# Expert loops: weights and biases of a block in one packed transfer, to a ring of eight, with the expert number read by SyncE alone

### Which function is being tuned?

```python
# L0: 24 experts, top 2, hidden width 512 (x: 4096 tokens x 128)
h = gelu(einsum('bsd,edf->besf', x, w1) + b1)
y = einsum('besf,efd->besd', h, w2) + b2
out = einsum('bse,besd->bsd', combine, y) + x       # combine: the two gates of a token, else 0

# L2: 8 experts and a fallback, top 2, hidden width 512, at most CAP = 320 tokens an expert
h = gelu(xf[idx] @ W1[e] + b1[e])
y = y.at[idx].add((h @ W2[e] + b2[e]) * w_e[idx])    # overflowing tokens: the fallback expert

# L3: 8 experts, top 1, hidden width 256, no biases
he = gelu(einsum('end,edh->enh', xe, expert_w1))
ye = einsum('enh,ehd->end', he, expert_w2)           # times the gate, then a layer norm
```

### What was edited?

W1, W2 and the biases of an expert are laid out on the host as one array of 128 rows (`pack`): per row W1 (512 numbers, 256 in the third layer), W2 rearranged (as many), and in the first two layers 4 numbers of the first bias and the second bias repeated over the rows (128). A row is 1156 numbers (4624 bytes), or 512 (2048 bytes) in the third layer. Each block loads its expert's array in one transfer into a ring of eight; a slot is loaded again when the second bias of the block eight before has been added (`yb_ready`), where W1's slot was before released by the first product (`u_psum`) of the block four before. SyncE alone reads the expert number, one read per block where it read four at a time; the other engines address the ring by fixed slots. The preloads of W2 and the biases in `norm` are gone. The loops are unrolled by eight instead of four, and the block loops run outside the scope that holds `XN`.

```diff
@@ -1283,7 +1283,7 @@
                     st_.link(dve.tensor_copy(token_of[:], tab[:]))
                     st_.close()
 
-        def sparse_experts(E, K, FC, w1, kept, W2, B1, b2s, w2_loaded, g, token_of, copy_of, expert_of, blocks, Y):
+        def sparse_experts(E, K, FC, pack, kept, g, token_of, copy_of, expert_of, blocks, Y):
 
 
             with ExitStack() as c2:
@@ -1291,31 +1291,30 @@
                     return hold(c2, n, shape)
                 F = FC * P
                 N = blocks
+                biased = pack.shape[2] > 2 * F
                 with ExitStack() as c3:
                     def sb3(n, shape):
                         return hold(c3, n, shape)
-                    xb, yb, W1 = sb3("xb", [P, 4, P]), sb3("yb", [P, 4, P]), sb3("W1", [P, 4, F])
+                    xb, yb = sb3("xb", [P, 4, P]), sb3("yb", [P, 4, P])
+                    We = sb3("We", [P, 8, pack.shape[2]])
                     xT, hT = sb3("xT", [P, 2, P]), sb3("hT", [P, 2, F])
-                    w1_loaded = [sig(f"ct_loaded{j}", len(range(j, N, 4))) for j in range(4)]
+                    w_loaded = [sig(f"vl_loaded{j}", len(range(j, N, 8))) for j in range(8)]
                     gathered = [sig(f"gathered{j}", len(range(j, N, 4))) for j in range(4)]
                     scattered = [sig(f"scattered{j}", len(range(j, N, 4))) for j in range(4)]
                     x_turned, xT_ready, u_psum = (sig(n, N) for n in ("x_turned", "xT_ready", "u_psum"))
                     h_ready, yb_psum, yb_ready = (sig(n, N) for n in ("h_ready", "yb_psum", "yb_ready"))
                     block = c3.enter_context(nc.Block())
-                    first, drain = 2, 6
+                    U, drain = 8, 4
 
                     def run(eng, stages):
 
-                        for x in range(4 * first):
-                            stages(x, x % 4, x // 4, lambda b: 0 <= b < N)
-                        with eng.Fori(first, N // 4) as i:
-                            for r_ in range(4):
-                                stages(i * 4 + r_, r_, i, lambda b: True)
-                        for x in range(N // 4 * 4, N + drain):
-                            stages(x, x % 4, x // 4, lambda b: 0 <= b < N)
-
-                    def expert(eng, b):
-                        return eng.value_load(expert_of[0:1, bass.ds(b, 1)], min_val=0, max_val=E - 1)
+                        for x in range(U):
+                            stages(x, x, 0, lambda b: 0 <= b < N)
+                        with eng.Fori(1, N // U) as i:
+                            for r_ in range(U):
+                                stages(i * U + r_, r_, i, lambda b: True)
+                        for x in range(N // U * U, N + drain):
+                            stages(x, x % U, x // U, lambda b: 0 <= b < N)
 
                     @block.gpsimd
                     def _(pool):
@@ -1338,101 +1337,76 @@
 
                     @block.sync
                     def _(sp):
-                        expert_at = {}
-
                         def stages(x, r_, i, ok):
-                            if r_ == 0:
-                                for n in range(4):
-                                    if ok(x + n):
-                                        expert_at[n] = expert(sp, x + n)
                             if ok(x):
-
-                                sp.wait_ge(*u_psum(x - 3))
-                                sp.dma_start(W1[:, r_, :], w1[bass.ds(expert_at[r_], 1)].rearrange("e p f -> p (e f)"))\
-                                    .then_inc(w1_loaded[r_].sem, 16)
+                                e = sp.value_load(expert_of[0:1, bass.ds(x, 1)], min_val=0, max_val=E - 1)
+
+                                sp.wait_ge(*yb_ready(x - 7))
+                                sp.dma_start(We[:, r_, :], pack[bass.ds(e, 1)].rearrange("e p f -> p (e f)"))\
+                                    .then_inc(w_loaded[r_].sem, 16)
                         run(sp, stages)
 
                     @block.tensor
                     def _(pe):
-
-                        pe.wait_ge(*w2_loaded)
-                        second_of = {}
-
                         def stages(x, r_, i, ok):
-                            if r_ == 0 and ok(x - 2):
-                                second_of[0] = expert(pe, x - 2)
                             b, q = x, r_ % 2
                             if ok(b):
-                                pe.wait_ge(*gathered[r_](i + 1))
+                                pe.wait_ge(*gathered[r_ % 4](i * 2 + r_ // 4 + 1))
 
                                 pe.wait_ge(*xT_ready(b - 1))
-                                pe.transpose(B[q][:, 0:P], xb[:, r_, :], ident).then_inc(x_turned.sem, 1)
-                            b, q = x - 1, (r_ - 1) % 2
+                                pe.transpose(B[q][:, 0:P], xb[:, r_ % 4, :], ident).then_inc(x_turned.sem, 1)
+                            b, q, j = x - 1, (r_ - 1) % 2, (r_ - 1) % 8
                             if ok(b):
-                                pe.wait_ge(*w1_loaded[(r_ - 1) % 4]((i if r_ else i - 1) + 1))
+                                pe.wait_ge(*w_loaded[j]((i if r_ else i - 1) + 1))
                                 pe.wait_ge(*xT_ready(b + 1))
                                 pe.wait_ge(*h_ready(b - 1))
                                 for c in range(FC):
-                                    ins = pe.matmul(B[2 + q][:, c * P:(c + 1) * P],
-                                                    W1[:, (r_ - 1) % 4, c * P:(c + 1) * P],
+                                    ins = pe.matmul(B[2 + q][:, c * P:(c + 1) * P], We[:, j, c * P:(c + 1) * P],
                                                     xT[:, q, :], start=True, stop=True)
                                 ins.then_inc(u_psum.sem, 1)
-                            if r_ < 3 and ok(x - 1):
-                                second_of[r_ + 1] = expert(pe, x - 1)
-                            b, q = x - 2, r_ % 2
+                            b, q, j = x - 2, r_ % 2, (r_ - 2) % 8
                             if ok(b):
-                                e = second_of[r_]
                                 pe.wait_ge(*h_ready(b + 1))
                                 pe.wait_ge(*yb_ready(b - 1))
-                                pe.sem_inc(sig.sems["pe_passed"], 1)
                                 for c in range(FC):
                                     ins = pe.matmul(B[6 + q][:, 0:P], hT[:, q, c * P:(c + 1) * P],
-                                                    W2[:, bass.ds(e, 1), c, :].rearrange("p e n -> p (e n)"),
-                                                    start=(c == 0), stop=(c == FC - 1))
+                                                    We[:, j, F + c * P:F + (c + 1) * P], start=(c == 0), stop=(c == FC - 1))
                                 ins.then_inc(yb_psum.sem, 1)
                         run(pe, stages)
 
                     @block.scalar
                     def _(act):
-                        act.wait_ge(*w2_loaded)
-
                         def stages(x, r_, i, ok):
-                            b, q = x - 1, (r_ - 1) % 2
+                            b, q, j = x - 1, (r_ - 1) % 2, (r_ - 1) % 8
                             if ok(b):
-                                e = expert(act, b)
                                 act.wait_ge(*u_psum(b + 1))
 
                                 act.wait_ge(*yb_psum(b - 1))
-                                act.sem_inc(sig.sems["act_passed"], 1)
                                 for c in range(FC):
                                     ins = act.activation(hT[:, q, c * P:(c + 1) * P], B[2 + q][:, c * P:(c + 1) * P], ACT.Gelu,
-                                                         bias=B1[:, bass.ds(e, 1), c])
+                                                         bias=We[:, j, 2 * F + c:2 * F + c + 1] if biased else v("zero"))
                                 ins.then_inc(h_ready.sem, 1)
                         run(act, stages)
 
                     @block.vector
                     def _(dve):
-                        dve.wait_ge(*w2_loaded)
-
                         def stages(x, r_, i, ok):
                             b, q = x, r_ % 2
                             if ok(b):
                                 dve.wait_ge(*x_turned(b + 1))
                                 dve.wait_ge(*u_psum(b - 1))
                                 dve.tensor_copy(xT[:, q, :], B[q][:, 0:P]).then_inc(xT_ready.sem, 1)
-                            b, q, j = x - 2, r_ % 2, (r_ - 2) % 4
+                            b, q, j = x - 2, r_ % 2, (r_ - 2) % 8
                             if ok(b):
-                                e = expert(dve, b) if b2s is not None else None
                                 dve.wait_ge(*yb_psum(b + 1))
 
                                 if not isinstance(b, int) or b >= 4:
-                                    dve.wait_ge(*scattered[j](i if r_ >= 2 else i - 1))
-                                if b2s is None:
```

(54 more changed lines are left out.)

### What does the profiler show before the change?

How to read it: one execution, slowest core, us unless ns; L and a number is a source line. 1 busy time by engine, 2 the same in 40 slices (tenths; PEclk the granted TensorE clock), 3 DMA queues, 4 the chain that set the end, 5 groups by cost and what they waited for, 6 DMA issues and landing times. The chain is left out here.

```text
span 3980.8 us, 103005 instructions
## 1 busy us (share of the span) xinstructions
PE 2877.7 (72%) x27576; PEld 2251.2 (57%) x27577; DVE 2642.2 (66%) x9070; ACT 1652.5 (42%) x5099; POOL 1510.7 (38%) x1417
## 2 busy tenths in 40 slices
PE   5862488389999788527999993147849999967662
PEld 3642477357777577414777772047727777746552
DVE  5976611378888755674888885862158888869734
ACT  1121044257777522213777775303417666621111
POOL 1520067335555300131555550006615555525252
PEclk9985599789999899768999996558969999979766
DMA  2001154311111000200232220014533434400122
GB/s 77 0 0 57 45 145 142 106 34 32 34 32 32 19 1 0 100 0 27 67 64 65 66 57 0 6 46 129 140 80 102 98 97 97 98 3 0 32 71 75
DMA packets 212938, 226.48 MB, mean 57 GB/s; under 512 B 30980, under 2 KB 180484, under 8 KB 212166
## 3 DMA queue, kind: packets, MB, share of 16 engines
q1 hardware_dynamic: 200166, 199.36, 19.0%
q0 software_dynamic: 12672, 25.98, 2.5%
HBM read 202.69 MB, written 22.55 MB: 57 GB/s over the span
## 5 line engine op out<-in xcount | busy, mean ns | idle before, releaser
L1656 POOL TENSOR_TENSOR sx<-sx,rs 128x1028 f32<-128x1028 f32 x384 | 731.6, 1905 | 698.6 <-DVE rs L1812 698.6
L1735 ACT ACTIVATE sx<-sx,nm 128x257 f32<-128x257 f32 x1536 | 770.5, 505 | 457.6 <-DVE nm L1829 457.6
L1829 DVE CUSTOM_DVE_ANT_0 sx<-bank,rows 128x257 f32<-128x257 f32 x1024 | 376.3, 423 | 3.1 <-PE bank L1725 2.6
L1408 ACT ACTIVATE hT<-bank,B 128x128 f32<-128x128 f32 x714 | 205.4, 367 | 324.9 <-PE bank L1376 322.8
L1803 DVE SCALAR_TENSOR_TENSOR a<-bank,V,C 128x128 f32<-128x128 f32 x384 | 134.8, 351 | 251.0 <-PE bank L1714 251.0
L1735 ACT ACTIVATION_READ_ACCUMULATOR sx<-sx,nm 128x1 f32 x1536 | 290.0, 189 | 0.0
L1725 PE MATMUL bank<-kT,qb 32*128 32x257 f32 x3072 | 276.5, 429 | 2.7 <-DVE nm L1829 2.7
L1778 DVE COPY pt<-bank 128x512 f32<-128x512 f32 x384 | 263.6, 687 | 7.7 <-issue 2.5
L1676 PE MATMUL bank<-C,sx 128*128 128x128 f32 x1536 | 251.8, 286 | 3.4 <-DVE a L1803 3.4
L1434 DVE TENSOR_TENSOR yb<-bank,b2s 128x128 f32<-128x128 f32 x159 | 46.4, 292 | 303.9 <-PE bank L1389 301.8
L1714 PE MATMUL bank<-pt,vs 128*32 128x128 f32 x6144 | 247.4, 279 | 0.0
(11 more groups left out here) (383 smaller groups left out, 6323.0 us busy)
## 6 DMA issues: line engine op xcount, KB each, us to landing
ct<-in_ctxT SPq DMA_DIRECT2D x384, 128.5 KB
W<-in_L_w SPq DMA_DIRECT2D x159, 256.0 KB
rows<-rows_x SPq DMA_DIRECT2D x256, 128.5 KB
keep<-rows_keep SPq DMA_DIRECT2D x128, 128.5 KB
yg<-copy_outs SPq DMA_DIRECT2D x40, 256.0 KB
token_rows<-XN SPq DMA_DIRECT2D x24, 256.0 KB, 2.3
vl<-last_v SPq DMA_DIRECT2D x384, 2.0 KB
W<-in_L_w SPq DMA_DIRECT2D x39, 128.0 KB
```

Source lines behind the costliest of these rows:

```text
L1656: pool.tensor_tensor(sx[:, j, :, 0:KEYS], sx[:, j, :, 0:KEYS], rs[:, j, :].unsqueeze(2).to_broadcast([P, 4, KEYS]), ALU.mult).then_inc(p_r ...
L1735: ins = act.activation(sx[:, j, h, 0:KEYS], sx[:, j, h, 0:KEYS], ACT.Exp, bias=nm[:, j, h:h + 1], scale=-1.0, accum_out=sm[:, j, h:h + 1])
L1829: dve.tensor_tensor_reduce(sx[:, j, h, 0:KEYS], B[h][:, 0:KEYS], add, -1.0, 3.0e38, ALU.add, ALU.min, nm[:, j, h:h + 1]).then_inc(s_summed ...
```

### How long did it take before?

| | |
|---|---|
| median of 3 runs | 3985.63 us (3983.87 to 3995.13) |
| profiled execution: its own time | 3982.62 us |
| profiled execution: span, granted clock | 3980.8 us, 0.858 |
| TensorE busy | 72% of the span |
| VectorE busy | 66% |
| ScalarE busy | 42% |
| GpSimd busy | 38% |
| DMA: HBM read, written | 202.69 MB, 22.55 MB |

### Did it help?

Run time went up by 1.7%.

The changed kernel takes 4059.59 us (median of 8 runs, 4044.1 to 4068.09) against 3990.1 us for the kernel before (8 runs, the three of the first table among them): a ratio of 1.0173, 95% interval 1.0156 to 1.019. It is slower by 69.5 us; the forecast was 33 us.

A forecast was written before the change was run, and what follows sets the result against it. GpSimd's serial queue was taken to set the pace, with gather latency already partly on the path. Later gathers 35, fuller queues 3, less 5 saved gave +33 us, so 4018 us; range 3962 to 4090 us.

The forecast's parts named there:

- this mechanism: Two large loops: gathers share busier DMA engines behind longer packets and land later, so scatters wait for `yb`; 35 us.
- the weights would be early: Expert loops: the ring of eight keeps the weights early despite 592 KB instead of 262 KB per block.
- the third loop unharmed: Third loop: it has slack and loads 262 KB a block, so the change there is about 0.
- the gathers' extra latency: Two large loops: about 0.45 us, half surfacing since a scatter lags two blocks; 0.22 x 159 = 35 us.
- a busy share of 80 to 99%: DMA engines that gathers share with the larger loads: predicted 80 to 99% busy, against 50% before.
- which finish long before the loops: Preloads of W2 and biases, ahead of the loops: removing them, with register reads, saves little, 5 us together.
- The register reads: Reads on TensorE, ScalarE and VectorE in the loops: no large wait shows them; with the preloads about 0.03 us a block, 5 us.
- 35 + 3 - 5 = +33 us: Whole kernel: 35 later gathers, 3 fuller queues at the three loop starts, less 5 for removed preloads and register reads.
- floor of 2.56 us a block: GpSimd's serial queue in the loops: one gather 0.968 us, one scatter 0.987 us, each with about 0.3 us of issue.

### Why the prediction had the direction right and the size wrong

**The main cause.** The change raises the load of a block from 262 to 592 KB. That makes the gathers land later, and GpSimd, which issues gather x and then scatter x - 4 in one serial order, waits for a block's result before it can go on. From a gather's issue to its transpose 3.56 and 3.62 us became 5.30 and 5.54 us in the two large loops, GpSimd's wait for `yb` in 200 us of the first loop rose from 23.1 to 50.3 us, and the two loops took 48.6 and 47.5 us longer. Three runs show it from three sides: with only W1's 262 KB loaded and all else of the change kept, the kernel took 3939.16 us, faster than before; with the wide load alone put into the old kernel it took 4053.2 us; with the wide loads kept and the gathers issued eight blocks ahead of the scatters it took 3920.58 us. Where gathers run four blocks ahead, latency and loop go together (issue to transpose, then us per block, in the first large loop): 3.39 and 2.60 with W1's bytes alone, 3.56 and 2.76 before, 4.49 and 3.01 with the wide load in two transfers, 4.82 and 3.03 with the load released as in the old kernel, 4.88 and 3.20 with the wide load in the old kernel, 5.30 and 3.31 after. The forecast named this mechanism, and rightly held that the weights would be early and the third loop unharmed (105.1 and 105.2 us).

**The term that was mis-sized.** I put the gathers' extra latency at 0.45 us and half of it on the path, 0.22 us a block, 35 us in all. Measured: 1.74 and 1.92 us of latency, 0.56 and 0.66 us a block, 96 us. So the latency was some four times too small; of it only a third came out, not half. The 0.45 us was set beside a busy share of 80 to 99%, without a row that turns a share into a latency. Nor does a busier engine by itself make a gather later: with the load in two transfers the share of the DMA engines in the first loop was 0.79 and the latency 4.49 us, against 0.72 and 5.30 us in the changed kernel. The runs and the trace show three things that the term left out:

- The moment of a load. The new wait releases it when a block's result is ready, which is when the scatter goes out and 1.4 us before the next gather, in places with three loads within 4 us. With the load released at the old moment (when the first product of the block four before is done), and nothing else altered, the kernel took 4016.38 us, 1.007 of the time before instead of 1.0173.
- How a load is cut. The same bytes in two transfers, with rows of 2048 and 2576 bytes instead of 4624, took 4013.55 us, at an equally busy DMA (62.7 against 59.5% for the loads). The Trainium skill, page "DMA: Bandwidth & Descriptors", section on queues, rings and completion order, states that a DMA engine takes turns between its queues packet by packet and finishes a packet before it turns to another queue. The run agrees with that in direction if a shorter row makes a shorter packet, which no run here shows; nor does it prove it, since the number of transfers changed as well.
- TensorE's clock. While it waits longer for gathers, the granted clock falls: 0.98 and 0.99 in the large loops before, 0.86 and 0.84 after, 0.54 in a stretch behind a wait of 3.91 us, where eight matmuls that otherwise take 1.06 us took 1.92. That lengthens the very path that the gather had delayed. With the gathers issued eight ahead the clock was 0.96 and 0.99. How many of the 96 us are the clock's was not isolated.

Each of the first two gives back some 40 us alone; no run has both, so whether they add up is open.

**The step that was wrong.** I let the preloads of W2 and the biases go for nothing, "which finish long before the loops". Their landing is indeed early (the last at 414.3 us, 80 us ahead of the first loop), but their issue was on the path. It held SyncE for 13.22, 4.09 and 2.94 us, the routing, which comes next, starts only when every engine has left the norm, and TensorE sat 20.23 us there; without the preloads it sat 0.93 us. The first loop starts 17.7 us earlier and the stretch before the second is 9.0 us shorter. With the preloads kept in the old kernel but in long rows, the issue took 1.4 us and the kernel 3955.85 us, ratio 0.9923, though the transfers still took until 409.3 us to land. The Trainium skill, page "DMA: Bandwidth & Descriptors", section on issuing engines not being separate DMA queues, calls the time to start a DMA usually small relative to the DMA itself. Here the issue of W2 in short rows held the queue for 13.22 us, and the same bytes in long rows took 17.2 us from issue to landing: it was not small relative to the DMA, and the measurement decides against the usual case.

**The register reads.** I gave them 5 us with the preloads. With the old bytes and the new control the three loops together were 11 us shorter than before; with wide loads released at the old moment, the loops took 15 us less under the new control than under the old. So the reads and the rest of the control together are worth some 11 to 15 us; the reads alone were not tested, and with the old bytes the second loop did not get shorter (212.1 against 206.7 us).

**The sum.** Forecast 35 + 3 - 5 = +33 us; measured +96 in the large loops, -27 ahead of them, about 0 elsewhere: +69.9 between the profiled executions, +69.5 between the medians. Two errors of opposite sign partly cancelled: the loops alone were missed by 61 us, the total by 37, and that is luck. The floor of 2.56 us a block that it rests on (a gather, a scatter and their issue) is not quite one: the third loop's 2.50 us lies under it, because its last scatters follow each other with no gather between them. The two parts, separated, are a gain: the stretches without the preloads' issue, and loops whose gathers run further ahead, together gave 0.9838 of the time before.

### What carries over to other kernels?

Before a transfer on a loop is made larger, look for the small transfers that share its engines and ask how far ahead of their use they are issued: raising that distance was worth 3.3% of the whole kernel here, with the same bytes. Ask also which event releases a large load, and what small transfer is issued just then. And a preload "off the path" is off it only if its issue is too: look at how long the issuing queue is held, and at who waits for that queue at the next barrier.

### What did the runs show of the hardware that was not expected?

Four transfers of W2 in 512-byte rows held SyncE's queue for 13.22 us, one transfer of the same 6144 KB in long rows for 0.51 us. From 387 to 400 us, during the long issue, the engines were at a share of 0.98 and moved 339 GB/s; why the queue was held so long can't be told from that. Rows of 4624 bytes moved little faster than rows of 2048: 36.01 MB in 59.5% of 200 us is 303 GB/s at full share, against 18.86 MB in 32.8%, 287 GB/s; 2048 and 2576 bytes, the load in two transfers, gave 39.18 MB in 62.7%, 312 GB/s. And the engines could be loaded to a share of 0.91 with gathers among the loads, without the first loop losing its pace, once the gathers were issued eight blocks ahead; in the second loop, at 0.95, TensorE began to wait for weights (8.0 us in all).
